# First tokens loaded first, start-up work turned into planned tasks, key rows in halves, value products in pairs of key blocks

## The chip, the cores and the metric

The kernel runs on one core of one Trainium2 chip. The metric is the device time of one execution in microseconds (us). Five engines run side by side from queues of their own, in the order in which their instructions were issued, and meet at semaphores: PE (TensorE) multiplies matrices, DVE (VectorE), ACT (ScalarE) and POOL (GpSimd) work on elements, and SP (SyncE) issues DMAs. PEld is PE's loading of weights, which overlaps its matmuls.

## The reference

For each of 8 sequences of 512 tokens of width 128 there are two layers, each of which adds to its input what it makes of the input's layer norm. Layer 0 is an attention with 16 heads of width 8. Layer 1 is a causal attention with normed queries and keys, followed by a router that picks 2 of 4 experts (small MLPs with hidden widths of 128 and 256); 32 of the 128 output columns take no part in it.

```
x = x + attn(_layernorm(x))      # zn = layernorm; qkv = zn @ w_qkv; softmax(q k / SCALING) v @ w_proj + b
x = x + ffn(_layernorm(x))       # causal attention, then
    moe = wts[:, 0:1] * o0 + wts[:, 1:2] * o1 + wts[:, 2:3] * o2 + wts[:, 3:4] * o3
```

All is float32. Scores are made of three bfloat16 parts of each query and key, six products of parts laid out as 48 rows beside each other, and two more rows that carry the negated maximum of the query's scores.

## The kernel before

**Attentions.** There are 16 attentions, 8 sequences by 2 layers, in the fixed order (0,0), (1,0), (0,1), (2,0), (1,1), ... (7,1), where (s, layer) names them. Each has a preparation and 16 steps; a step is one group of 4 heads with one block of 128 keys. The preparation makes queries and keys (`qk`), splits them into bfloat16 parts (`part1`, `part2`), and writes the parts as rows per token: ACT writes the rows of the queries (`parts_in_rows`), POOL those of the keys and the last part of the queries (its own `parts_in_rows`, L642 to L651). SP then turns the rows with 12 DMA transposes in three tasks of four (`rows` 0, 1, 2: first half of the keys, queries, second half of the keys; a half of `k_tok` holds every other head). `k_tok` is there once, all else of the rows twice (`SET`).

**One attention.** PE makes 64 `score` tiles, which DVE reduces to maxima (L926); POOL puts the maxima in the query rows (`max_rows`), and PE and ACT turn these again. PE then makes each step's scores a second time with keys as rows and the maximum taken off (`shifted`, L1116, two halves a step), ACT takes the exponential of each half into `probs` (L786), which has room for RING = 4 steps, and in layer 1 POOL clears what the mask forbids on the diagonal (L669). `values` (L1135) multiplies a step's four heads with the values: four float32 matmuls on four tiles of 32 columns of the array, 8 instructions in the profile. Four steps add up in the PSUM bank `pv`, which ACT then copies.

**PSUM.** Two `wide` tiles take turns for `qk`, `shifted` and the experts, three `small` ones for scores and the rest. A PE task waits until the tile it takes is free.

**The start.** Before any planned task SP issues 26 loads of weights, all on the semaphore `w_loaded` (L502 to L520), then its planned tasks, of which the first is the load of sequence 0's tokens (L532). PE waits for all weights, turns 31 blocks of them in 4 rounds (L1030) and makes three small tables; ACT and DVE copy the rounds to `wt`. POOL makes constants and then clears `q_tok`, `v_one` and `k_tok` (L586 to L593). The engines begin planned work after that.

**The order.** Class `Plan` writes the order of all planned tasks on every engine. Each task has a cost, tasks it comes after, and a rank: the longest way of costs from it to the end (`way`) plus an offset in us from the table `FIRST`, looked up under its name and under its name with its first argument after the sequence. Engine by engine, the plan runs time forward and begins the ready task of the highest rank. `AHEAD` and `FEED` raise scores (for DVE) and shifted scores (for ACT) where the fed engine would soon have none. The result is a static order; on the chip each engine follows it and waits where something is late.

## Time and profile before

| what | before |
| --- | --- |
| median of 3 runs | 1115.36 us (1114.59 to 1115.40) |
| the profiled execution, its time | 1114.57 us |
| its span in the trace | 1112.9 us |
| mean granted clock of TensorE | 0.964 of full speed |
| PE busy | 1004.4 us, 90% |
| DVE busy | 775.5 us, 70% |
| ACT busy | 759.0 us, 68% |
| POOL busy | 353.9 us, 32% |

The span runs from the first to the last instruction of the trace; 1.7 us of the execution's time lie outside it. Busy times are unions, so a busy PE may still hold a matmul that waits in its pipeline. In timeline rows below, the second number is the length of the merged row, "xN" counts its instructions, and the brackets give idle time before it and what ended it. A matmul row's end is modelled and reaches some 0.06 to 0.17 us past the start of the next one: for how long PE is taken, starts are compared.

### The profile page before, as it was taken

How to read it: one execution, taken by the hardware profiler on the slowest of the kernel's cores; microseconds unless marked ns; L12 is line 12 of the kernel's file. 1: busy time of each engine (PE TensorE's matmuls, PEld its weight loads, DVE VectorE, ACT ScalarE, POOL GpSimd, SP SyncE). 2: the span in 40 equal slices, each digit the busy share in tenths (PEclk: the TensorE clock that was granted, in tenths of full speed). 3: DMA queues.
4: the chain of work that ended last, by engine and by line, in shares of the span. 5: the costliest groups of instructions: out<-in, count | busy, mean ns of one | idle time of the engine just before them, and what ended most of it. 6: DMA issues, size and time to landing. Idle time of an engine off the chain costs nothing.

```text
span 1112.9 us, 19195 instructions
## 1 busy us (share of the span) xinstructions
PE 1004.4 (90%) x6722; PEld 509.5 (46%) x6834; DVE 775.5 (70%) x1791; ACT 759.0 (68%) x1086; POOL 353.9 (32%) x691
## 2 busy tenths in 40 slices
PE   2289997878999999999999999999999999899966
PEld 2233333433445544564455544554455535465434
DVE  1378884889878787868878787878776777525611
ACT  1247786548877788768877787868877687844742
POOL 7420022523324521533232431441252303341421
PEclk9569998989999999999999999999999999999969
DMA  3371006704260152406070334206060600070000
GB/s 92 64 148 26 1 11 114 124 1 72 43 114 11 33 93 31 94 1 123 1 124 1 71 54 72 54 11 114 2 114 1 121 4 2 1 123 1 11 1 10
DMA packets 215373, 58.09 MB, mean 52 GB/s; under 512 B 203881, under 2 KB 215278, under 8 KB 215278
## 3 DMA queue, kind: packets, MB, share of 16 engines
q1 hardware_dynamic: 215278, 56.85, 28.2%
q8 instruction: 56, 0.92, 0.4%
q14 instruction: 39, 0.32, 0.1%
HBM read 4.40 MB, written 2.10 MB: 6 GB/s over the span
## 4 chain that ended last, share of the span: by engine, by line
PE 73%; ACT 7%; issue 6%; DVE 5%; SPq 4%; POOL 2%; DMA 1%; POOLq 1%; DVEq 0%; ACTq 0%
PE pv L1135 15%; PE wide L1116 13%; PE small L1089 13%; PE wide L1179 12%; PE wide L1193 5%; ACT probs L786 4%; PE small L1041 4%; PE wide L1063 3%; PE small L1103 2%; DVE neg_max L926 2%; PE small L1092 2%; SPq L550 2%; SPq L545 2%; PE small L1156 1%; PE small L1073 1%
## 5 line engine op out<-in xcount | busy, mean ns | idle before, releaser
L926 DVE TENSOR_REDUCE neg_max<-small 128x1 f32<-128x512 f32 (+3 forms) x1024 | 554.3, 586 | 140.7 <-PE small L1092 93.2
L786 ACT ACTIVATE probs<-wide 128x1024 f32<-128x1024 f32 (+3 forms) x512 | 418.3, 864 | 95.1 <-PE wide L1116 50.6
L1089 PE MATMUL small<-k_t,q_t 128*128 128x512 bf16 (+3 forms) x950 | 297.3, 344 | 12.6 <-DVE neg_max L926 10.1
L1116 PE MATMUL wide<-q_t,k_t 128*128 128x512 bf16 (+3 forms) x986 | 253.3, 341 | 21.4 <-ACT probs L786 10.4
L1135 PE MATMUL pv<-probs,v_one 128*32 128x512 f32 (+3 forms) x2048 | 227.8, 524 | 1.9 <-POOL probs L669 1.3
L1089 PEld LDWEIGHTS small<-k_t,q_t 128*128 128x128 bf16 x1024 | 98.9, 98 | 216.7 <-issue 77.3
L660 POOL CAST q_tok<-neg_max 128x16 bf16<-128x16 f32 x64 | 16.4, 256 | 407.8 <-DVE neg_max L926 407.8
L669 POOL TENSOR_SCALAR_AFFINE_SELECT probs<-probs 128x256 f32<-128x256 f32 x256 | 103.1, 417 | 125.1 <-ACT probs L786 122.7
L1116 PEld LDWEIGHTS wide<-q_t,k_t 128*128 128x128 bf16 x1024 | 79.1, 98 | 112.5 <-ACT probs L786 50.7
L1092 PE MATMUL small<-mask_qk,id_b 128*128 128x128 bf16 x512 | 108.8, 221 | 3.0 <-issue 1.0
L777 ACT ACTIVATE q_t<-small 128x1024 bf16<-128x1024 bf16 x64 | 65.4, 1023 | 39.9 <-PE small L1103 39.7
L1135 PEld LDWEIGHTS pv<-probs,v_one 128*32 128x32 f32 x2048 | 42.5, 108 | 74.2 <-issue 56.6
L1179 PE MATMUL wide<-n_t,wt 128*128 128x512 f32 x144 | 71.2, 624 | 1.2 <-ACT room L820 0.8
L820 ACT ACTIVATE room<-wide 128x1024 f32<-128x1024 f32 x48 | 48.8, 1021 | 34.3 <-PE wide L1179 34.1
L1179 PE MATMUL wide<-room,wt 128*128 128x512 f32 x160 | 70.8, 594 | 1.3 <-ACT room L820 1.3
L1193 PEld LDWEIGHTS wide<-wt,room 128*128 128x128 f32 x512 | 58.4, 192 | 7.6 <-DVE room L1016 3.4
L1193 PE MATMUL wide<-wt,room 128*128 128x96 f32 x512 | 59.5, 276 | 1.9 <-ACT room L820 1.3
L1092 PEld LDWEIGHTS small<-mask_qk,id_b 128*128 128x128 bf16 x512 | 50.6, 99 | 21.1 <-issue 4.9
L1016 DVE TENSOR_TENSOR room<-wide,wts 128x768 f32<-128x768 f32 x16 | 15.3, 958 | 51.8 <-PE wide L1193 41.0
L1179 PEld LDWEIGHTS wide<-room,wt 128*128 128x128 f32 x160 | 29.6, 190 | 38.0 <-issue 29.8
L598 POOL TENSOR_TENSOR room<-room 128x384 f32<-128x384 f32 (+1 forms) x32 | 25.4, 793 | 62.4 <-DVE room L1016 60.2
L796 ACT ACTIVATE o_t<-pv 128x512 f32<-128x512 f32 x64 | 38.6, 604 | 9.0 <-PE pv L1135 8.1
(135 smaller groups left out, 1053.3 us busy)
## 6 DMA issues: line engine op xcount, KB each, us to landing
x<-in_L_attn_z_dram SPq DMA_DIRECT2D x8, 256.0 KB, 3.0
k_t<-k_tok SPq DMA_TRANSPOSE x128, 3.4
out_dram<-x SPq DMA_DIRECT2D x8, 256.0 KB, 2.3
q_t<-q_tok SPq DMA_TRANSPOSE x64, 3.4
room<-in_L_ffn_e_l_dram SPq DMA_DIRECT2D x2, 256.0 KB
room<-in_L_ffn_e_up_dram SPq DMA_DIRECT2D x2, 128.0 KB
room<-in_L_ffn_e_w_dram SPq DMA_DIRECT2D x2, 128.0 KB
room<-in_L_ffn_e_l_dram SPq DMA_DIRECT2D x2, 128.0 KB
```

What stands on the lines that cost most here:

```text
L669: nc.gpsimd.affine_select(out=diagonal, in_=diagonal, compare_op=ALU.is_ge, fill=0.0, base=0, pattern=[[0, 2], [1, P]], channel_multiplier ...
L777: nc.scalar.activation(flat(q_t[SET[s, layer]][:, 2 * g:2 * g + 2, :]), bank[:, :].bitcast(BF16), ACT.Copy).then_inc(free, 1)
L786: nc.scalar.activation(probs[:, step % RING, 2 * half:2 * half + 2, c0:], bank[:, :, c0:], ACT.Exp).then_inc(free, 1)
L820: ins = nc.scalar.activation(hid[target], bank[:, :, :], fn)
L926: ins = nc.vector.tensor_reduce(neg_max[:, SET[s, layer], qb, h:h + 1], bank[:, 0:width], AX.X, ALU.max, negate=True)
L1041: ins = nc.tensor.transpose(bank[:, P * k:P * (k + 1)], src(k), id_f[:, :])
L1089: ins = nc.tensor.matmul(bank[:, 0:width], q_t[SET[s, layer]][:, h // 2, P * qb:P * (qb + 1)], k_t[SET[s, layer]][:, h % 2, h // 2, 0:widt ...
L1092: ins = nc.tensor.matmul(bank[:, P * qb:width], id_b[:, :], mask_qk[:, :], start=False, stop=True)
L1116: ins = nc.tensor.matmul(bank[:, k, c0:], k_t[SET[s, layer]][:, k, pair, P * kb:P * (kb + 1)], q_t[SET[s, layer]][:, pair, c0:], start=Tru ...
L1135: ins = nc.tensor.matmul(pv[32 * j:32 * j + 32, c0:], v_one[SET[s, layer]][:, kb, GROUP * g + j, :], probs[:, step % RING, j, c0:], start= ...
L1179: ins = nc.tensor.matmul(bank[:, a, :], wt[:, at + len(srcs) * a + k, :], moving, start=(k == 0), stop=(k == len(srcs) - 1))
L1193: ins = nc.tensor.matmul(bank[:, b, OUTC * e:OUTC * (e + 1)], hid[source][:, a, tokens], wt[:, at + a, KEPT:], start=(a == 0), stop=(a == 1))
```

## The change

1. `load` of sequence 0 comes first on SP. The weights follow as two planned tasks: 10 small loads with the semaphore `first_loaded`, then 16 with `w_loaded`. The first layer's `wqkv` is readied by ACT after the first ten.
2. The turning of weights is five planned tasks `turn` on PE with their copies on ACT and DVE; who needs turned weights waits for these.
3. Clearing is planned: `clear_k` 0, 1 and `clear_v` 0, 1 on POOL, `clear_q` 0, 1 on DVE.
4. POOL's `parts_in_rows` becomes `k_rows` 0, `k_rows` 1 and `q_rest`. SP's first transposes wait for `k_rows` 0 alone, and a half of `k_tok` may be overwritten once its own transposes have landed.
5. `values` does two steps (two blocks of keys) in one task, and so waits for four halves of `probs`.
6. `FIRST`, `AHEAD` and `FEED` get new numbers, so the order changes everywhere.

```
-AHEAD = 1.2
-FEED = {"dve": 300.0, "act": 0.0}
+AHEAD = 0.8
+FEED = {"dve": 200.0, "act": 100.0}
-VALUES = ((1.0,) * 4, (1.0, 0.8, 0.58, 0.38))
+VALUES = ((1.85,) * 2, (1.65, 0.81))
...
+        do("sp", ("weights", 0), 3.6, ("sp", ("load", 0)))
+        do("sp", ("weights", 1), 9.0, ("sp", ("weights", 0)))
+        do("act", ("weights", 0), 1.0, ("sp", ("weights", 0)))
+        for u in range(W_SETUP):
+            do("pe", ("turn", u), 1.6, ("sp", ("weights", 1)), take="wide")
+            do("dve" if u % 2 else "act", ("turn", u), 1.2, ("pe", ("turn", u)), give=("turn", u))
...
+        for i in range(2):
+            do("pool", ("clear_k", i), 3.6, ("pool", ("clear_k", 0)) if i else None)
+            do("pool", ("clear_v", i), 2.1)
+            do("dve", ("clear_q", i), 2.2)
...
-        do("pool", ("parts_in_rows", s, layer), 6.4, ("act", ("part2", s, layer)), prior("sp", "rows", 2), same_set("sp", "rows", 1),
-           same_set("pe", "max_rows", GROUPS - 1))
-        do("sp", ("rows", s, layer, 0), 6.0, ("pool", ("parts_in_rows", s, layer)), same_set("pe", "shifted", STEPS - 1, 1))
+        for a in range(2):
+            do("pool", ("k_rows", s, layer, a), 2.45, ("act", ("part2", s, layer)), prior("sp", "rows", 2 * a),
+               None if before else ("pool", ("clear_k", 1)), ("pool", ("k_rows", s, layer, 0)) if a else None)
+        do("pool", ("q_rest", s, layer), 1.7, ("act", ("part2", s, layer)), None if before else ("dve", ("clear_q", SET[s, layer])),
+           same_set("sp", "rows", 1), same_set("pe", "max_rows", GROUPS - 1), ("pool", ("k_rows", s, layer, 0)))
+        do("sp", ("rows", s, layer, 0), 6.0, ("pool", ("k_rows", s, layer, 0)), same_set("pe", "shifted", STEPS - 1, 1))
...
-            do("pe", task, VALUES[layer][kb], (made, ("shifted", s, layer, i, 0)), (made, ("shifted", s, layer, i, 1)),
+            if i % 2 == 0:
+                continue
+            do("pe", task, VALUES[layer][kb // 2], *(("pool" if layer else "act", ("shifted", s, layer, j, half)) for j in (i - 1, i) for half in range(2)),
...
-FIRST = {"apply": -10, "att_t": 37, "down": 27, "expert": -118, "group_out": -50, "head_rms": 18, "load": -220,
+FIRST = {"apply": -114, "att_t": 22, "clear_k": 42, "clear_q": -105, "clear_v": 41, "down": 6, "expert": -274,
+         "part1": -59, "part2": -165, "parts_in_rows": 47, "project": 80, "q_rest": 41, "qk": -70, "res1": -223,
+         "route": -73, "router": 172, "rows": 147, "score": -49, "shifted": 22, "stats": -173, "store": 4,
+         ("shifted", 1): -41, ("stats", 0): -37, ("stats", 1): 56, ("stats", 2): 101, ("stats", 3): -10,
...
+                if name == "clear_k":
+                    nc.gpsimd.memset(k_tok[:, s, :, :, :, :].rearrange("p t h b r -> p (t h b r)"), 0.0)
+                    pool.drain()
+                    nc.gpsimd.memset(k_tok[:, s, :, :, s, MAX_ROW:MAX_ROW + 2].rearrange("p t h r -> p (t h) r"), 1.0)
...
+                    for i in (last - 1, last):
+                        for half in range(2):
+                            if layer:
+                                pe.wait_ge(masked, MASKED_BY["shifted", s, layer, i, half])
+                            else:
+                                freed(pe, ("shifted", s, layer, i, half))
...
+                    for i in (last - 1, last):
+                        g, kb = divmod(i, BLOCKS)
+                        c0, step = P * kb if layer else 0, STEP_AT[s, layer, i]
+                        for j in range(GROUP):
+                            ins = nc.tensor.matmul(pv[32 * j:32 * j + 32, c0:], v_one[SET[s, layer]][:, kb, GROUP * g + j, :],
+                                                   probs[:, step % RING, j, c0:], start=(kb == 0), stop=(kb == BLOCKS - 1),
+                                                   tile_position=(0, 32 * j))
+                        ins.then_inc(pv_done, 1)
```

## Rows read from the trace of the kernel before

**Rows 1.** Busy time per stretch: PE, PEld, DVE, ACT, POOL, then granted clock.
```profile
60.00:140.00 80.00, 76.00 (x417) 27.33 (x425) 68.85 (x119) 55.20 (x60) 8.52 (x21) 0.92 0.26 50
140.00:260.00 120.00, 96.12 (x619) 43.48 (x627) 92.08 (x226) 75.57 (x113) 44.65 (x84) 0.93 0.33 58
300.00:1000.00 700.00, 682.45 (x4773) 353.41 (x4852) 525.43 (x1217) 527.13 (x771) 230.86 (x464) 1.00 0.30 54
```
**Rows 2.** Groups by line: busy us, mean ns of one, idle before and its releasers.
```profile
L926 DVE TENSOR_REDUCE neg_max<-small 128x1 f32<-128x512 f32 (+3 forms) x1024 | 554.3, 586 | 140.7 <-PE small L1092 93.2 <-PE small L1089 34.0 <-remote 7.5
L786 ACT ACTIVATE probs<-wide 128x1024 f32<-128x1024 f32 (+3 forms) x512 | 418.3, 864 | 95.1 <-PE wide L1116 50.6 <-PE pv L1135 40.4 <-issue 0.2
L1135 PE MATMUL pv<-probs,v_one 128*32 128x512 f32 (+3 forms) x2048 | 227.8, 524 | 1.9 <-POOL probs L669 1.3
```
**Rows 3.** Timeline of 0 to 60 us: from the loads to the first normed tokens.
```profile
12.62 22.53 SPq L532 DMA_DIRECT2D x<-in_L_attn_z_dram  x2
...
15.69 6.49 PE L1030 MATMUL wide<-id_f,room 128*128 128x128 f32 x31 [15.69 <-DMA room<-in_L_ffn_e_out_dram]
...
24.00 0.87 DVE L857 BATCH_NORM_STATS2 bn<-x 128x6 f32<-128x128 f32 x4
...
25.48 0.20 POOL L598 TENSOR_TENSOR ms<-mv,eps 128x4 f32<-128x4 f32 x1 [4.42 <-DVE mv L860]
...
32.13 1.08 PE L1041 MATMUL small<-id_f,n 128*128 128x128 f32 x4 [9.45 <-DVE n L875]
```
**Rows 4.** The same timeline: POOL clears rows; the longest DVE copy.
```profile
3.24 3.52 POOL L587 MEMSET q_tok<- 128x4096 bf16 x1
...
6.69 1.81 POOL L588 MEMSET v_one<- 128x2048 f32 x1
...
13.64 6.93 POOL L589 MEMSET k_tok<- 128x8192 bf16 x1
...
19.40 1.22 DVE L830 COPY wt<-wide 128x1024 f32<-128x1024 f32 x1 [19.40 <-PE wide L1030]
```
**Rows 5.** Timelines of 0 to 80 us: key rows, transposes, first scores.
```profile
42.35 0.67 POOL L642 TENSOR_TENSOR k_tok<-rest,part 128x256 bf16<-128x256 f32 x1 [7.61 <-ACT part L749]
...
44.30 0.67 POOL L642 TENSOR_TENSOR k_tok<-rest,part 128x256 bf16<-128x256 f32 x1
...
46.38 5.46 SPq L550 DMA_TRANSPOSE k_t<-k_tok  x4
...
62.23 1.06 PE L1089 MATMUL small<-k_t,q_t 128*128 128x512 bf16 x2 [0.22 <-DMA k_t<-k_tok]
```
**Rows 6.** What PE's queue waited for before L1135: us, times.
```profile
  POOL probs L669: 12.1, 35
  ACT probs L786: 1.8, 5
```
**Rows 7.** Timeline of PE, 500 to 520 us: one step of values among scores.
```profile
508.01 0.38 PE L1089 MATMUL small<-k_t,q_t 128*128 128x512 bf16 x1
508.32 1.07 PE L1135 MATMUL pv<-probs,v_one 128*32 128x512 f32 x8
509.32 0.39 PE L1089 MATMUL small<-k_t,q_t 128*128 128x512 bf16 x1
509.55 0.60 PE L1041 MATMUL small<-id_f,o_t 128*128 128x128 f32 x4
```
**Rows 8.** Timeline of PE: first and last of the steps that stand together.
```profile
146.51 1.92 PE L1135 MATMUL pv<-probs,v_one 128*32 128x512 f32 x16
148.37 0.39 PE L1089 MATMUL small<-k_t,q_t 128*128 128x512 bf16 x1
...
1054.32 1.00 PE L1135 MATMUL pv<-probs,v_one 128*32 128x256 f32 x16
```
**Rows 9.** Busy time of PE on the tile pv per stretch, with its instructions.
```profile
60.00:140.00 80.00, 20.25 (x152) 0.92 0.26 50
...
300.00:1000.00 700.00, 162.03 (x1472) 1.00 0.30 54
```

More of the change, by code:

```diff
@@ L118, in tasks @@
                    past("act", "apply", s, 4, back=2) if w == 2 else None)
-            do("pool", ("res1", s), 2.6, ("dve", ("apply", s, 1)), chain("stats", 2))
+            do("pool", ("res1", s), 2.6, ("dve", ("apply", s, 1)), chain("stats", 2), ("dve", ("turn", W_SETUP)) if s == 0 else None)
             for w in range(3):
@@ L326, in head_block @@
+STEP_TASK = [("values", s, layer, i | 1) for s, layer in ATTENTIONS for i in range(STEPS)]
 def head_block(tile):
@@ L1042, in by_token, with weights @@
                 ins.then_inc(full, 1)
+            def weights(s, layer):
+                if s == 0 and layer == 0:
+                    pe.wait_ge(wqkv_ready, 1)
+                elif s == 0:
+                    for u in range(W_SETUP):
+                        freed(pe, ("turn", u))
             EXPERT_IN = ((E1_W1, 2, None), (E1_W2, 2, None), (E2_L1, 2, None), (E3_DOWN, 1, None), (E2_L2, 2, "h_l1"),
@@ L1049, in _ @@
                 task = (name, s, *args)
-                if name == "norm_t":
+                if name == "turn" and s < W_SETUP:
+                    pe.wait_ge(w_loaded, 16 * W_LOADS)
+                    bank, full = take(pe, task)
+                    for k in range(8 * s, min(8 * s + 8, NWT)):
+                        ins = nc.tensor.transpose(bank[:, k % 8 // 4, k % 4 * P:k % 4 * P + P], stage[:, k, :], id_f[:, :])
+                    ins.then_inc(full, 1)
+                elif name == "turn":
+                    pe.wait_ge(first_loaded, 16 * W_FIRST)
+                    bank, full = take(pe, task)
+                    nc.tensor.transpose(bank[:, 0:EXPERTS], gate_raw[:, :], id_f[0:EXPERTS, 0:EXPERTS])
+                    nc.tensor.matmul(bank[:, 128:128 + D + 2 * HD], ones_row[:, :], row[:, :], start=True, stop=True).then_inc(full, 1)
+                elif name == "norm_t":
                     w = args[0]
@@ L1058, in _ @@
                     freed(pe, ("norm_t", s, layer))
+                    weights(s, layer)
                     bank, full = take(pe, task)
```

294 lines of the change are left out of this document (149 added, 145 removed).

## The prediction

> **What bounds the kernel now.** The page's busy times come first: PE 90% of the span, DVE 70%, ACT 68% (the table above). A mean hides stages, so the table of stretches comes next [rows 1]. From 300 to 1000 us PE is busy for 682.45 of 700 us, DVE for 525, ACT for 527: there the kernel is as long as PE's work, and DVE and ACT have a quarter to spare. From 60 to 140 us it is 76.0 of 80. From 140 to 260 us PE idles 23.9 of 120 us: this is where the first causal attention and the third sequence are prepared, with little other work at hand. Then the groups by line: DVE's idle time before its maxima and ACT's before the exponentials end mostly on PE (L1092, L1089, L1116, L1135), while the idle time before PE's `values` is 1.9 us in all [rows 2]. PE is late and the others wait for it. So two things shorten this kernel: PE time taken out of the full stretches, and less time before the first score and at the turn near 140 to 260 us. The start is read from the timeline: PE's first work is at 15.69 us, when the last weight has landed, the first statistics are made at 24.00 us and the first score stands at 62.23 us [rows 3, 5].
>
> **Part 1, the start.** Before, tokens are issued at 12.62 us behind 26 weights, and DVE gets to them at 24.00 only because it first copies turned weights. PE turns the first normed tokens at 32.13 us [rows 3]. Now the tokens are the first load. The first ten weights are issued next: 26 take until 12.62 us today [rows 3], so ten and the tokens take some 5 us, no hindrance to work at 20 us. What decides is POOL, which makes the reciprocal root of each norm between two DVE steps (today the first at 25.48 us [rows 3]). POOL has the constants until 3.24 us, as now, and then the plan's order. The rank is way plus offset. `clear_k` has +42 and `clear_v` +41; `stats` of the first norm has -173 - 37 = -210. The first `stats` has a longer way than the clears: by some 11 us against `clear_k` 1 (two norms, `qk` and parts against one clear), by about 50 against `clear_v` 0 (rows, transposes and the first scores lie between), and by about 45 more (an attention's scores) against `clear_v` 1. That is my count with the plan's costs, and none comes near the 251 of the offsets. So all four clears stand before the first `stats`. Their price: 6.93 for `k_tok`, 2 x 1.81 for `v_one` [rows 4], some 0.2 for each of four short memsets and 0.5 for drains, estimated: 11.9 us. 3.2 + 11.9 gives 15.1, say 15.3 us for the first `stats` on POOL against 25.48: the chain to the scores begins 10.2 us earlier.
>
> On DVE the two `clear_q` may stand first. No row has a memset of DVE. POOL's of this size takes 3.52 us, and by DVE's 1.22 us for 1024 elements 4096 would take 4.9 us [rows 4], so two take 0 to 9.8 us. They end by 10.6 us, the statistics (0.87 and 0.4 us) by 12, under the cover of POOL's 15.3: I take them at nothing. The cover is gone only if POOL's clears come later, and then they cost up to 6 us. The Trainium skill, VectorE: DVE Perf Modes, section Zero memsets can be issued as uint32 (trn2), says that a memset takes one cycle per element whatever the type, and half of that for 2-byte zeros if issued as 4-byte words; at the 0.96 GHz of that page this is an estimate of 4.3 or 2.1 us each, and by either the sum stays as it is.
>
> The turning of weights needs all weights, some 0.4 us later than today's 15.69 because of the tokens' issue. It costs PE 6.49 us as now, and falls between 16 and 26 us, where PE has only the first `norm_t` (due at 32.13 - 10.2 = 21.9) and `qk`. One round is 1.6 us, so at worst 1.6 us is added to the chain if a round stands just ahead. I take zero. The copies move from before the chain to beside it: two on ACT of about 1 us could delay `qk`'s.
>
> **Part 2, halves of the key rows.** POOL's two halves begin at 42.35 and 44.30 us, and SP's first transposes at 46.38 [rows 5]. They now go at 44.4: 2.0 us. The queries' last part is ready at 47.5 in today's times, before four transposes of 5.46 us have been issued, so it stays covered. The first score goes from 62.23 to 62.23 - 10.2 - 2.0 = 50.0 us, **12.2 us** earlier. That wait ended on a transpose's landing, 0.22 us after PE had nothing else [rows 5]. In later preparations the 2 us count only where PE waits, at the turn of 140 to 260 us: between 0 and 3 preparations, 0 to 6 us; I take one, **2 us**. The tasks that are moved apart also let masks of layer 1 in between, which before stood behind 5.2 us of rows; the wait of PE for masks is 12.1 us in total [rows 6], so no more than that is to be had.
>
> **Part 3, two steps of values together.** From score to next task PE takes 0.23 us (509.32 to 509.55), but 0.31 into a step of values (508.01 to 508.32), and the step of 8 instructions holds it for 1.00 (to 509.32) [rows 7]. So a full step costs 1.00 + 0.09. Two full steps together hold it 148.37 - 146.51 = 1.86 [rows 8]. Apart: 2 x 1.09 = 2.18; together 1.86 + 0.09 = 1.95: **0.23 us** less. For the narrower pairs of layer 1 I take the same, since what is saved is the way out of one step and into the next, not columns; that is an estimate. The trace thus shows a price for going into values and out again. The Trainium skill, TensorEngine Tiling (Array Packing), section Key Properties, says that a change of tiling mode drains TensorE, and the trace agrees.
>
> There are 2048 instructions [rows 2], 256 steps, 128 pairs. 19 rows of 16 or 24 instructions, with 20 joints, show that today's order puts some together already; the first is at 146.51 and the last at 1054.32 us [rows 8]. 128 - 20 = 108 joints at 0.23 give 25 us of PE's time. It counts where PE is full: of the 256 steps, 19 (152 instructions) lie in 60 to 140 us, 184 (1472) in 300 to 1000 [rows 9], and I count 12 of the others, 84%: **21 us**. Elsewhere the saving widens an idle gap.
>
> What is added: a pair waits for four halves of `probs`, and in layer 1 for four masks. Behind it on PE stand scores and shifted scores, for which DVE and ACT wait. Meanwhile DVE has three tiles of 0.6 us and ACT two of 1.0 in PSUM, about the 1.86 us that the pair takes. So one pair starves neither for long, and both have a quarter of their time to spare.
>
> **Part 4, the new order.** `FIRST`, `AHEAD` and `FEED` change every engine's order. Today's order leaves 17.5 us idle in 300 to 1000 us and 23.9 in 140 to 260 [rows 1]. The new one can win a part of these or add as much; I take 0, with bounds of -12 and +12. The end, where one sequence's experts run alone, has the same tasks in a chain: 0.
>
> **Sum.** 1114.57 - 12.2 - 2 - 21 = 1079.4 in the profiled execution, which is 0.8 us under the median of the three runs: **1080 us**.
>
> **Rivals.**
> A. The clears do not hold the first norm. Then the chain begins when the tokens have landed, at about 4.5 us (the last weight, issued ahead of 12.62, had landed 3.1 us later; the first issue ends near 1.3 us) against 24.00 [rows 3]: 19.5 us in place of 10.2, or 1071; with some of part 4, 1058 to 1071. For it: only 0.2 + 1.0 us of POOL are needed per norm, twice. Against it: the offsets.
> B. PE's time saved does not show, because the chain of preparations (norms, parts, 12 transposes, maxima) sets the pace once PE is faster. Then the start's 12 us and a few us remain: 1095 to 1106. For it: the idle 23.9 us at 140 to 260 us. Against: 17.5 idle us in 700, spread thin.
> C. Slower: pairs wait. Each pair needs the last of four exponentials (0.86 us mean, about 1.0 for a full half [rows 2]) and PE's queue behind it stands. Today's single steps wait 12.1 + 1.8 us in all [rows 6], because an order with finer tasks has other work until the data is there. Let every pair wait s: the time is 1080 + 128 s, and from s = 0.29 it is above 1117. Half of an exponential, 0.5 us a pair, gives 1144. Against it: the plan knows the four halves, and PE has 1.7 us of shifted scores and 1.8 of scores per pair in layer 0 to put before it.
> D. The change does not do what it says at the start: clears, turning and copies eat what the earlier tokens bring, and only part 3 shows: 1092, inside the range.
>
> **How the numbers follow.** Forecast, 1070 to 1092 with D: 0.55. A, down to 1058: 0.16. B: 0.20. C: 0.07. Within 0.2%: 0.02. Bounds of part 4 and these reach from 1058 to 1104, which leaves out C, the upper edge of B and the lower edge of A, under 2 in 10. A difference of 0.2%, 2.2 us, is about what measurement can tell from no change. Faster has 0.91, same 0.02, slower 0.07.
>
> **What would show it.** Right: the first POOL `stats` near 15 us behind four clears; the first score near 50 us; L1135 in rows of 16 instructions, its busy time near 200 us in place of 227.8; PE still 97% busy from 300 to 1000 us with the repeating stretch some 2.5 us shorter per sequence. Wrong: idle before L1135 well over 14 us (C); PE under 95% busy in the middle (B); the first score near 41 us (A). If the time misses while these hold, it is part 4, and the idle time at 140 to 260 us tells by how much.

## The result, and the profile after

| what | before | after |
| --- | --- | --- |
| median beside each other on one chip | 1115.4 us (1114.59 to 1116.89, 5 runs) | 1106.85 us (1102.80 to 1107.46, 5 runs) |
| the profiled execution, its time | 1114.57 us | 1107.46 us |
| its span | 1112.9 us | 1105.7 us |

The ratio is 0.9913, with a 95% interval from 0.9899 to 0.9926: faster by 8.6 us. The forecast was 1080 us, 35 us faster, with a range from 1058 to 1104. The sign came true; the size missed by 27 us, and the time lies above the range.

The page of the kernel after: its line of busy times (PE, PEld, DVE, ACT, POOL), then groups by line (busy us, mean ns of one, idle before and its releaser).

```profile
PE 994.8 (90%) x6724; PEld 510.6 (46%) x6834; DVE 780.2 (71%) x1792; ACT 776.0 (70%) x1101; POOL 350.2 (32%) x690
...
L981 DVE TENSOR_REDUCE neg_max<-small 128x1 f32<-128x512 f32 (+3 forms) x1024 | 550.2, 585 | 161.2 <-PE small L1159 89.8
L836 ACT ACTIVATE probs<-wide 128x1024 f32<-128x1024 f32 (+3 forms) x512 | 413.7, 867 | 81.0 <-PE wide L1183 78.4
L1156 PE MATMUL small<-k_t,q_t 128*128 128x512 bf16 (+3 forms) x946 | 294.5, 345 | 25.5 <-DVE neg_max L981 19.3
L1183 PE MATMUL wide<-q_t,k_t 128*128 128x512 bf16 (+3 forms) x992 | 253.2, 342 | 24.4 <-ACT probs L836 15.2
L1204 PE MATMUL pv<-probs,v_one 128*32 128x512 f32 (+3 forms) x2048 | 206.6, 521 | 8.8 <-ACT probs L836 4.8
```

L1204 is the line of `values`, L1135 in [rows 2]: 206.6 us in place of 227.8. The 21 us are out of its busy time; the forecast said near 200 us. PE as a whole gave up only 9.6 us (1004.4 to 994.8): a busy matmul may hold a wait. The scores (L1156) now wait 19.3 us for `neg_max`, the maxima of DVE that free their PSUM tiles; in the same group of the kernel before (L1089) it was 10.1. DVE's own idle time before its maxima rose from 140.7 us [rows 2] to 161.2. So PE waits for DVE at some times and DVE for PE at others. These two numbers alone do not tell a bad order from a good one: they are nearly the same in e5 below, which is 26 us faster.

Busy time per stretch of the kernel after, columns as in [rows 1]:

```profile
60.00:140.00 80.00, 73.33 (x423) 29.28 (x430) 64.48 (x124) 54.19 (x69) 9.30 (x20) 0.95 0.17 34
140.00:260.00 120.00, 99.78 (x704) 46.81 (x716) 100.28 (x228) 83.13 (x115) 41.52 (x84) 0.97 0.43 75
300.00:1000.00 700.00, 667.00 (x4654) 349.67 (x4733) 518.85 (x1189) 529.00 (x757) 233.13 (x465) 1.00 0.30 54
...
1047.00:1105.00 58.00, 48.29 (x226) 29.81 (x224) 13.13 (x31) 23.30 (x34) 11.23 (x15) 0.97 0.03 10
```

From 300 to 1000 us PE idles 33.0 us; it was 17.5 [rows 1]. The stretch that the prediction called full is 95% full. From 140 to 260 us PE idles 20.2 us; it was 23.9.

Where on the way the time was won and lost is read from one row per attention: ACT copies `pv` out for the last time (`o_t<-pv`). These are the 1st, 4th and 16th of the 16 attentions, first of the kernel before, then of the kernel after (start us, us, engine, line, operation):

```profile
127.98 0.60 ACT L796 ACTIVATE o_t<-pv 128x512 f32<-128x512 f32 x1 [0.17 <-PE pv L1135]
...
323.56 0.60 ACT L796 ACTIVATE o_t<-pv 128x512 f32<-128x512 f32 x1 [0.60 <-PE pv L1135]
...
1063.33 0.60 ACT L796 ACTIVATE o_t<-pv 128x512 f32<-128x512 f32 x1 [1.25 <-PE pv L1135]
```

```profile
115.83 0.60 ACT L846 ACTIVATE o_t<-pv 128x512 f32<-128x512 f32 x1 [0.92 <-PE pv L1204]
...
305.96 0.60 ACT L846 ACTIVATE o_t<-pv 128x512 f32<-128x512 f32 x1 [0.94 <-PE pv L1204]
...
1046.54 0.60 ACT L846 ACTIVATE o_t<-pv 128x512 f32<-128x512 f32 x1 [0.72 <-PE pv L1204]
```

Differences of these starts, and the rest of the span, give four legs. The same table holds the experiments below, all from the same row of each:

| kernel (us) | to 1st | 1st to 4th | 4th to 16th | rest | span |
| --- | --- | --- | --- | --- | --- |
| before | 128.0 | 195.6 | 739.8 | 49.6 | 1112.9 |
| after | 115.8 | 190.1 | 740.6 | 59.2 | 1105.7 |
| e1, before with joined pairs | 130.4 | 199.5 | 761.0 | 49.9 | 1140.8 |
| e2, after with split pairs | 117.3 | 194.1 | 758.3 | 59.2 | 1128.9 |
| e3, before with the new start | 116.6 | 198.5 | 740.8 | 50.0 | 1105.8 |
| e5, after in another order | 115.6 | 184.7 | 723.1 | 58.2 | 1081.6 |
| e6, single steps in another order | 111.6 | 192.7 | 736.8 | 47.8 | 1088.9 |
| e12, e5 with other clears | 110.0 | 182.2 | 722.0 | 58.0 | 1072.2 |

From before to after: -12.2, -5.5, +0.8 and +9.6 us. The forecast had -12.2 for the start, -2 for the turn, -21 spread over the full stretches, and 0 at the end. Legs one and two came as forecast or better; leg three, where 21 us should have come out, gave nothing, and the end became longer. A part of that end is work moved there: PE is busy for 48.3 us of it, against 33.52 before:

```profile
1063.00:1112.90 49.90, 33.52 (x138) 20.22 (x130) 7.82 (x28) 15.13 (x26) 6.79 (x9) 0.80 0.02 6
```

So the middle lost 15 us of work to the end and became no shorter. The last two legs together took 789.3 us before and 799.7 after.

The start of the kernel after, timelines of several engines:

```profile
3.24 3.52 POOL L628 MEMSET k_tok<- 128x4096 bf16 x1
...
5.30 0.87 DVE L911 BATCH_NORM_STATS2 bn<-x 128x6 f32<-128x128 f32 x4
...
15.10 0.20 POOL L623 TENSOR_TENSOR ms<-mv,eps 128x4 f32<-128x4 f32 x1
...
21.66 0.66 PE L1085 MATMUL small<-id_f,n 128*128 128x128 f32 x4 [1.86 <-DVE n L929]
...
33.97 5.45 SPq L586 DMA_TRANSPOSE k_t<-k_tok  x4
...
47.31 0.60 PE L1156 MATMUL small<-k_t,q_t 128*128 128x512 bf16 x2
...
50.54 9.65 DVE L981 TENSOR_REDUCE neg_max<-small 128x1 f32<-128x512 f32 x16
```

The tokens' statistics are there from 6.6 us, and POOL gets to them at 15.10, behind its four clears (25.48 us in [rows 3]). First transposes at 33.97 (46.38 in [rows 5]); first score at 47.31 (62.23 in [rows 5]). DVE takes the first maximum at 50.54, since it makes `part1` of the second sequence first; it did so before as well, with the first maximum at 63.63: 13.1 us earlier. What stands last ahead of the first score on PE is in both kernels the second sequence's `qk` and `v` (before: until 62.02; after: until 47.21), and the first score starts 0.1 to 0.2 us later. So it follows that sequence's norm and not the transposes. The rows, before (the first two) and after:

```profile
60.10 1.92 PE L1073 MATMUL small<-wqkv,n_t 128*128 128x128 f32 x8
...
63.63 2.48 DVE L926 TENSOR_REDUCE neg_max<-small 128x1 f32<-128x512 f32 x4
...
43.59 3.62 PE L1129 MATMUL wide<-wqkv,n_t 128*128 128x256 f32 x8
```

### The profile page after: what moved, and what is told of

It is laid out like the page before. It is cut to its first block, busy times and chain, and to the rows that moved or that the text cites. A ratio compares the mean times of both kernels' runs of the same rounds, so it can differ in the third digit from the quotient of the medians.

```text
span 1105.7 us, 19260 instructions
## 1 busy us (share of the span) xinstructions
PE 994.8 (90%) x6724; PEld 510.6 (46%) x6834; DVE 780.2 (71%) x1792; ACT 776.0 (70%) x1101; POOL 350.2 (32%) x690
## 4 chain that ended last, share of the span: by engine, by line
PE 60%; ACT 13%; issue 12%; DVE 8%; POOL 3%; POOLq 2%; DVEq 1%; another core or an unknown queue 0%; SPq 0%; DMA 0%; ACTq 0%
PE pv L1204 13%; PE wide L1250 11%; PE wide L1183 10%; PE small L1156 9%; ACT probs L836 7%; PE wide L1264 5%; DVE neg_max L981 5%; PE small L1085 4%; PE small L1159 2%; PE wide L1129 2%; PE small L1170 1%; PE small L1225 1%; ACT q_t L827 1%; DVE y L929 1%; PE small L1140 1%
## 5 line engine op out<-in xcount | busy, mean ns | idle before, releaser
L981 DVE TENSOR_REDUCE neg_max<-small 128x1 f32<-128x512 f32 (+3 forms) x1024 | 550.2, 585 | 161.2 <-PE small L1159 89.8
L836 ACT ACTIVATE probs<-wide 128x1024 f32<-128x1024 f32 (+3 forms) x512 | 413.7, 867 | 81.0 <-PE wide L1183 78.4
L1156 PE MATMUL small<-k_t,q_t 128*128 128x512 bf16 (+3 forms) x946 | 294.5, 345 | 25.5 <-DVE neg_max L981 19.3
L1204 PE MATMUL pv<-probs,v_one 128*32 128x512 f32 (+3 forms) x2048 | 206.6, 521 | 8.8 <-ACT probs L836 4.8
L1156 PEld LDWEIGHTS small<-k_t,q_t 128*128 128x128 bf16 x1024 | 98.4, 98 | 199.7 <-DVE neg_max L981 78.4
L702 POOL CAST q_tok<-neg_max 128x16 bf16<-128x16 f32 x64 | 20.0, 313 | 308.1 <-DVE neg_max L981 307.6
L1204 PEld LDWEIGHTS pv<-probs,v_one 128*32 128x32 f32 x2048 | 55.3, 109 | 109.3 <-issue 87.9
L1250 PE MATMUL wide<-room,wt 128*128 128x512 f32 x160 | 73.5, 598 | 1.9 <-ACT room L870 1.7
L1264 PEld LDWEIGHTS wide<-wt,room 128*128 128x128 f32 x512 | 58.2, 192 | 4.0 <-issue 3.7
L1071 DVE TENSOR_TENSOR room<-wide,wts 128x768 f32<-128x768 f32 x16 | 15.3, 958 | 47.1 <-PE wide L1264 41.7
L679 POOL TENSOR_TENSOR k_tok<-rest,part 128x256 bf16<-128x256 f32 x32 | 21.3, 666 | 82.9 <-ACT part L795 82.9
L1085 PE MATMUL small<-id_f,o_t 128*128 128x128 f32 x256 | 39.7, 278 | 5.6 <-DVE neg_max L981 5.1
## 6 DMA issues: line engine op xcount, KB each, us to landing
room<-in_L_ffn_e_up_dram SPq DMA_DIRECT2D x2, 128.0 KB, 2.4
room<-in_L_ffn_e_w_dram SPq DMA_DIRECT2D x2, 128.0 KB, 2.3
room<-in_L_ffn_e_l_dram SPq DMA_DIRECT2D x2, 128.0 KB, 2.8
```

What stands on the lines that cost most here:

```text
L836: nc.scalar.activation(probs[:, step % RING, 2 * half:2 * half + 2, c0:], bank[:, :, c0:], ACT.Exp).then_inc(free, 1)
L981: ins = nc.vector.tensor_reduce(neg_max[:, SET[s, layer], qb, h:h + 1], bank[:, 0:width], AX.X, ALU.max, negate=True)
L1085: ins = nc.tensor.transpose(bank[:, P * k:P * (k + 1)], src(k), id_f[:, :])
L1156: ins = nc.tensor.matmul(bank[:, 0:width], q_t[SET[s, layer]][:, h // 2, P * qb:P * (qb + 1)], k_t[SET[s, layer]][:, h % 2, h // 2, 0:widt ...
L1204: ins = nc.tensor.matmul(pv[32 * j:32 * j + 32, c0:], v_one[SET[s, layer]][:, kb, GROUP * g + j, :], probs[:, step % RING, j, c0:], start= ...
L1250: ins = nc.tensor.matmul(bank[:, a, :], wt[:, at + len(srcs) * a + k, :], moving, start=(k == 0), stop=(k == len(srcs) - 1))
```

## The experiments

A joint is a place where two steps of `values` follow each other on PE's list; before has 21, after 129, so the 108 new ones of the prediction are right. Two questions were open: what each part is worth alone, and whether the missing 27 us are lost to pairs as such (rival C) or to the order (part 4). The search of e5, e6, e11 and e12 is this: begin with an existing order, move single tasks on their engine's list, and keep a move that makes the plan's simulated run shorter, with the plan's own costs and 0.23 us taken off a task of `values` that follows another. The kernel before ran beside each experiment, with medians from 1114.2 to 1115.8 us; where two experiments are set against each other, it is by their medians. Set against each other by their ratios to the kernel before, the distances come out up to 2.3 us different: after to e2 26.2 us in place of 24.6, after to e5 23.4 in place of 25.7.

**e1_join: pairs alone.** The kernel before; on PE's list the two steps of a pair are put together, where the second stood or up to 16 tasks ahead of it.

```
+        for s, layer in ATTENTIONS:
+            for i in range(0, STEPS, 2):
+                two, pe_order = [("values", s, layer, i), ("values", s, layer, i + 1)], plan.order["pe"]
+                at = pe_order.index(two[1]) - 1 - next(places)
+                others = [task for task in pe_order if task not in two]
+                plan.order["pe"] = others[:at] + two + others[at:]
```

> The kernel before with one edit: in PE's order the two steps of values of each pair stand next to each other; each pair stands at that place between its two old places (mostly 0 to 8 tasks ahead of the odd step's) at which the plan's costs give the shortest time. All else, the start and all other orders too, is as before. Theory P (the forecast's: PE's own time is what counts, 0.23 us for each of about 107 new joints, 25 us, 21 of them in full stretches): 1115 - 21 = 1094 us, busy time of L1135 near 206. Theory C (the pair takes away the fine order that kept DVE and ACT fed, and PE then waits for scores and banks to come free): no faster, 1115 to 1145 us, although L1135's busy time falls by the same 20 us.

Measured: 1140.29 us against 1114.21, ratio 1.0228 [1.0207, 1.0250]: 26 us slower. Its groups of PE:

```profile
L1096 PE MATMUL small<-k_t,q_t 128*128 128x512 bf16 (+3 forms) x953 | 298.5, 345 | 23.8 <-DVE neg_max L933 15.1
...
L1142 PE MATMUL pv<-probs,v_one 128*32 128x512 f32 (+3 forms) x2048 | 207.5, 521 | 2.3 <-POOL probs L676 1.4
```

The joints paid as promised, 207.5 us in place of 227.8, and the idle time before `values` is still only 2.3 us. The loss stands elsewhere: the scores' idle time went from 12.6 us to 23.8, and leg three from 739.8 to 761.0 us. DVE's idle time before its maxima rose from 140.7 to 168.1 us and ACT's before the exponentials from 95.1 to 112.7. This fits a PE that is on a pair while DVE and ACT run out of tiles; no run tests it apart. In an order made for single steps a pair costs more than it saves. The costs of the plan had it: when each engine's list is run through the plan's rules, with 0.23 us off for a step that follows another, before takes 1085.3 us and e1 1115.7.

**e2_split: the joints alone.** The kernel after, with a score between the two steps of 101 of its 128 pairs (the expectation says 100), and no other task moved.

```
-                    layer, last = args
+                    layer, last, part = args
...
-                    for i in (last - 1, last):
+                    for i in (last - 1 + part,):
...
+            elif pe_order and pe_order[-1][0] == "values" and pe_order[-2][0] == "values" and task[0] == "score":
+                pe_order.insert(-1, task)
```

> The changed kernel with one edit: between the two steps of 100 of the 128 pairs of values PE does one score (the one just ahead of or behind the pair), so that it goes out of values and in again; the waits ahead of the pair and all else stay. Theory P (PE's time is the bound): 100 x 0.23 = 23 us more, 1130 us. Theory C (PE loses more to waits for DVE and ACT than it saves, and has room): part of the 23 us is hidden by waits that are there anyway, 5 to 15 us more, 1112 to 1122.

Measured: 1131.44 us, ratio 1.0148 [1.0126, 1.0170], 24.6 us above the kernel after. Busy time of `values` is 227.5 us again:

```profile
L1216 PE MATMUL pv<-probs,v_one 128*32 128x512 f32 (+3 forms) x2048 | 227.5, 526 | 14.9 <-ACT probs L847 5.1 <-POOL probs L722 5.0 <-issue 3.3
```

24.6 / 101 = 0.24 us for each joint (0.26 by the ratios), against 0.23 in the prediction. The idle time before `values` is in it: it rose from 8.8 to 14.9 us, so 0.24 is more than the joint alone. The price is right within that, and in this order it counts in full. So pairs do not fail to save; something else takes the saving back.

**e3_start and e4_start_halves: the start alone, then the halves too.** Both have the tasks of after with single steps of `values`, in the order of the kernel before, kept as a stored list. The start's tasks are put in ahead: POOL's list begins with `clear_k` 0, 1 and `clear_v` 0, 1, and PE's with `turn` 4, 0, 1, `norm_t` of sequence 0, `turn` 2, 3. Nothing behind them is moved. In e3 the rows of the keys stay whole, by these lines, which e4 does not have:

```
                         sp.wait_ge(ktok_ready[1][layer], s + 1)
...
                         pool.wait_ge(kt_landed[0][SET[taken]], 16 * BLOCKS * USE[taken])
                         pool.wait_ge(kt_landed[1][SET[taken]], 16 * BLOCKS * USE[taken])
```

> The changed kernel's start alone: its loads, turning and clearing as planned tasks, but all other tasks in the order of the kernel before, with steps of values one by one and the key rows waited for as one. Theory S (the start brings what the maxima's start shows, 63.63 - 50.54 = 13.1 us, and the middle runs as it did): 1102 us, that is as fast as or faster than the whole change at 1106.9, so that pairs and new order together cost 4 us. Rival (the start's gain is lost in the turn at 140 to 260 us, where another chain ends last): 1108 to 1115 us.

> As e3_start, but with the halves of the key rows as in the changed kernel (the first transposes wait for the first half alone, a half of k_tok may be overwritten when its own transposes have landed). My step: 2 us at the first score and about 2 us at one later preparation, 1098 to 1101 us. Rival (the order was written for the whole and does not use the halves): within 1 us of e3_start.

Measured: e3 1105.22 us, ratio 0.9912 [0.9888, 0.9936]; e4 1104.84 us, 0.9911 [0.9883, 0.9938]. The start alone gives 9 us, between its two expectations: as much as the whole change. The halves give 0.4 us in the old order, which the spread of e4 (1102.61 to 1108.70) does not tell from nothing. Pairs and the new order together, from e4 to after, make 2.0 us more (0.2 by the ratios): nothing, although the saved joints are in that sum. Here too the plan's own costs had it: its figure for after (`span`) is 1094.2 us, and e3's order, with single steps, comes to 1094.7 by the same rules, although they charge two full steps 2.00 us and a pair 1.85.

**e5_pairs_reordered and e6_single_reordered: the order alone.** e5 has every task of after, its pairs and its costs, in an order found by the search; e6 the same with single steps, of which the search put 45 next to each other. The plan's `run` reads the order from a stored list:

```
     def run(self):
...
+        self.order, self.fills = eval(zlib.decompress(base64.b85decode("".join(ORDER))).decode())
```

> The changed kernel, all its tasks and its pairs of values, with other orders on the five engines: a local search moved single tasks up and down, and kept what made the plan's own time shorter (97 to 64 us above 1000 in its costs, where the changed kernel's order stands at 97). Theory O (pairs are worth their 0.23 us each, and it is the new order that lost it by making PE wait for DVE's and ACT's tiles): the changed kernel ran 8 us over the plan's figure, so 1073 us, with under 6 us of waits of PE per sequence in the middle. Theory C (a pair itself, with its wait for four halves, makes these waits, whatever the order): no faster than 1100.

> The same search for the same time, from e4_start_halves: steps of values are single tasks that may stand anywhere, with 45 of 256 next to each other. Theory O: 1057 + 8 = 1066 us, so that freely placed steps are as good as pairs. If pairs are what counts, it is slower than e5_pairs_reordered by the 80 joints it lacks at 0.23, 19 us: 1092.

Measured: e5 1081.16 us (1080.61 to 1083.35), ratio 0.9703 [0.9683, 0.9722]; e6 1091.25 us, 0.9787 [0.9764, 0.9810]. e5 is 8 us above its expectation. e5 in the same views (a stretch, then its line of busy times and groups):

```profile
300.00:1000.00 700.00, 673.44 (x4803) 358.28 (x4887) 525.56 (x1211) 538.64 (x782) 234.48 (x480) 1.00 0.31 53
```

```profile
PE 983.9 (91%) x6719; PEld 507.8 (47%) x6834; DVE 782.7 (72%) x1792; ACT 777.1 (72%) x1100; POOL 344.6 (32%) x690
...
L1156 DVE TENSOR_REDUCE neg_max<-small 128x1 f32<-128x512 f32 (+3 forms) x1024 | 553.7, 584 | 154.7 <-PE small L1334 85.6
...
L1331 PE MATMUL small<-k_t,q_t 128*128 128x512 bf16 (+3 forms) x941 | 286.7, 342 | 25.0 <-DVE neg_max L1156 18.3
L1358 PE MATMUL wide<-q_t,k_t 128*128 128x512 bf16 (+3 forms) x992 | 253.6, 340 | 21.3 <-ACT probs L1011 13.0 <-issue 1.3 <-ACT room L1045 1.2
L1379 PE MATMUL pv<-probs,v_one 128*32 128x512 f32 (+3 forms) x2048 | 205.7, 520 | 1.0 <-ACT o_t L1021 0.3 <-issue 0.3
```

The same tasks with the same costs run 25.7 us faster than after: of the 24.1 us of the span, 5.4 come from the second leg, 17.5 from the third, 1.0 from the end. PE's idle time before `values` fell from 8.8 us to 1.0, and its busy time from 994.8 to 983.9 us with the same work: from 300 to 1000 us, at full clock in both, it does 4803 instructions in 673 busy us, and in after 4654 in 667. So some of after's busy time is waiting. It is shown by this that pairs as such do not stand in the way, and that between two orders of the same tasks lie 26 us. e5 lands within 1.2 us of the forecast by luck: the forecast had 21 us for pairs and nothing for the order, and the search gains by itself. It takes single steps from 1104.8 (e4) to 1091.3 us (e6), 13.6 us, and from there to e5 are 10. The search thus gave more than half of the way, and pairs less than half of their 21 us.

e5 also loads ACT's tables 40 times, where after does so 41 times and before 26 (1.28 us each), and keeps the long end of 58 us; so neither the table loads nor the end set after apart from e5. Both may be in the 10 us between e6 and e5: e6 has 28 loads and an end of 47.8 us. By the plan e6 should have been shorter than e5 (1057 us against 1064), and was not. The plan charges a full step 1.00 us and a full pair 1.85, where the rows of before give 1.09 and 1.95 [rows 7, 8]; as an estimate, 256 x 0.09 - 128 x 0.10, this flatters e6 by some 10 of the 17 us. The rest is open.

**e8_whole_rows: the halves in the new order.** The kernel after, where SP's first transposes wait for both halves and POOL's rows for all transposes:

```
+                        sp.wait_ge(ktok_ready[1][layer], s + 1)
...
-                        pool.wait_ge(kt_landed[a][SET[taken]], 16 * BLOCKS * USE[taken])
+                        pool.wait_ge(kt_landed[0][SET[taken]], 16 * BLOCKS * USE[taken])
+                        pool.wait_ge(kt_landed[1][SET[taken]], 16 * BLOCKS * USE[taken])
```

> The changed kernel with the halves of the key rows undone: SP's first transposes wait for both halves, and POOL writes a half only when both halves of the last preparation have landed; all orders stay. POOL does q_rest between the halves in this order, so the first score comes 1.95 + 1.3 = 3.2 us later. By my step: 3 us at the start and up to 3 at the turn, 1110 to 1113. Rival (covered elsewhere): within 1.5 us of 1106.9.

Measured: 1114.36 us (1110.60 to 1115.17), ratio 0.9987 [0.9974, 1.0000]: 7.5 us above after by the medians, 8.3 by the ratios; 1110 to 1113 was expected. In the old order the halves were worth 0.4 us. In this one `q_rest` stands between the halves, so undoing them moves the first transposes by 3.5 us (33.97 to 37.47), and the legs lose 0.7, 2.5 and 4.0 us. A part that is worth nothing in one order is worth 7.5 us in another that leans on it: parts do not add up across orders.

**e10_tokens_last: the title of the change.** The kernel after with the load of the first tokens put back behind the weights.

```
+        plan.order["sp"].remove(("load", 0))
+        plan.order["sp"].insert(2, ("load", 0))
```

> The kernel after with the load of the first tokens put back behind all loads of weights on SP. Theory (POOL's four clears hold the first norm until 15.1 us whatever the tokens do): the tokens land near 16 us, DVE's first statistics end near 17.5 and POOL's root follows at 17.5 in place of 15.1, so the time is that of after plus 1 to 3 us, 1108 to 1110. Rival (it is the load of the tokens that brings the start's gain): the gain of 9 us goes, 1114 to 1117.

Measured: 1107.32 us, ratio 0.9928 [0.9911, 0.9944], 0.5 us above after by the medians and 1.7 by the ratios; 1108 to 1110 was expected. Its start:

```profile
14.99 0.20 POOL L638 MEMSET v_one<- 128x64 f32 x1
...
16.69 0.87 DVE L913 BATCH_NORM_STATS2 bn<-x 128x6 f32<-128x128 f32 x4 [11.48 <-DMA x<-in_L_attn_z_dram]
...
18.10 0.20 POOL L625 TENSOR_TENSOR ms<-mv,eps 128x4 f32<-128x4 f32 x1 [2.91 <-DVE mv L916]
```

The first root, POOL's step of the first norm, moves from 15.10 to 18.10 us, and 0.5 to 1.7 us of that reach the end. So most of the start's gain does not come from the early tokens: POOL's clears hold their norm. It is put down to the weights' turning, whose copies stood ahead of the first statistics on DVE until 24.00 us [rows 3]; that is read from the trace, and no run puts the turning back alone.

**e7_early and e9_dve_clears: is the start's second half to be had?** e7 takes the norm out from behind the clears: POOL's clears stand between the roots, and PE turns weights after the first `qk`.

```
+        moved("pool", [("clear_v", 0), ("stats", 0, 0), ("clear_k", 0), ("stats", 0, 1), ("clear_k", 1), ("res1", 0), ("stats", 1, 0),
...
+        moved("pe", [("turn", 4), ("norm_t", 0, 0), ("v", 0, 0), ("qk", 0, 0), ("turn", 0), ("turn", 1), ("turn", 2), ("turn", 3)])
...
+        moved("dve", [("clear_q", 0), ("clear_q", 1), ("stats", 0, 0), ("turn", 4), ("apply", 0, 0), ("stats", 0, 1), ("apply", 0, 1),
```

> The changed kernel with one edit at the start: POOL makes the first norm's root behind clear_v 0 alone, the other clears stand between and behind the two roots, and PE, ACT and DVE do the first sequence's norm_t, v, qk and parts ahead of the turning of weights. By my step (clears hold the norm until 15.1 us) PE turns the first tokens at about 14.5 us in place of 21.7. The first maxima wait on DVE for the second sequence's part1, which gets 4 to 5 us earlier. If the start is carried to the end: 1102 us. Rival (later waits swallow it, as 4 of 13 us were lost in e3_start): 1104 to 1107.

Measured: 1111.96 us (1110.13 to 1114.78), ratio 0.9972 [0.9960, 0.9983]: 5 us slower than after, where 5 us faster was expected and 1104 to 1107 was the rival. Its timeline says why the first norm is not as early as it should be:

```profile
8.03 3.52 POOL L641 MEMSET k_tok<- 128x4096 bf16 x1
...
8.32 3.87 DVE L942 TENSOR_SCALAR z<-x,mv,rstd 128x128 f32<-128x128 f32 x4
...
14.98 3.51 POOL L641 MEMSET k_tok<- 128x4096 bf16 x1
15.06 4.08 DVE L942 TENSOR_SCALAR n<-z,mv,rstd 128x128 f32<-128x128 f32 x4 [1.47 <-POOL rstd L671]
```

Four normalizing steps of DVE take 1.11 us in after, and here 3.87 and 4.08: they end at 12.19 and 19.14 us, both 0.65 us after POOL's memset has ended (11.55 and 18.49). These steps do not get done while POOL clears. Not all of DVE stands still: its first statistics in after run beside a clear and take 0.87 us. The norm is at PE at 19.20 us all the same, ahead of after's 21.66; that e7 is slower comes later, where the first maximum stands at 56.78 us (50.54 in after) behind the second sequence's `part1`. e9 tests the clears: nearly the same early order (`clear_v` 1 comes earlier on POOL, and a few tasks of ACT and DVE are moved), but the clears of `k_tok` on DVE.

```
-                    nc.gpsimd.memset(k_tok[:, s, :, :, :, :].rearrange("p t h b r -> p (t h b r)"), 0.0)
+                    nc.vector.memset(k_tok[:, s, :, :, :, :].rearrange("p t h b r -> p (t h b r)"), 0.0)
```

> The kernel after, with the same early first norm, first queries and keys ahead of the turning of weights as in e7_early, but with the two clears of k_tok on DVE (between its norm steps), so that no long clear of POOL runs beside DVE's normalizing steps. Theory (POOL's memset holds up DVE's float32 steps from SBUF): the first two normalizing steps take 1.1 us each in place of 3.87 and 4.08, the first normed tokens reach PE near 13 us (19.20 in e7_early, 21.66 after), the first maxima come 5 us or more ahead of e7_early's 56.78, and the time is 1099 to 1105. Rival (what was lost in e7_early came from its order alone, for example from the late turning of weights): the steps' durations do not matter, and the time stays at 1107 to 1113.

```profile
7.63 0.93 DVE L1106 TENSOR_SCALAR z<-x,mv,rstd 128x128 f32<-128x128 f32 x4
...
11.34 1.80 POOL L804 MEMSET v_one<- 128x2048 f32 x1
11.43 2.37 DVE L1106 TENSOR_SCALAR n<-z,mv,rstd 128x128 f32<-128x128 f32 x4 [0.92 <-POOL rstd L828]
...
13.85 1.12 PE L1262 MATMUL small<-id_f,n 128*128 128x128 f32 x4 [6.35 <-DVE n L1106]
...
14.17 1.76 DVE L1063 MEMSET k_tok<- 128x2048 uint32 x1 [0.37 <-issue]
```

Measured: 1106.71 us, ratio 0.9917 [0.9899, 0.9935], 5.3 us faster than e7, but level with after and 1.7 us above the expected range. The 5.3 us hold those moved tasks too. The mechanism held: without a clear beside it the first step takes 0.93 us, the second, which ran beside the 1.80 us clear of `v_one`, took 2.37, and again ended 0.66 us after it. The first normed tokens are at PE at 13.85 us in place of 19.20, the first maximum at 51.50 in place of 56.78. That is no earlier than after's 50.54: the first maximum waits for the norm of the second sequence, and DVE made that late here. An early first norm alone buys nothing.

**e11 and e12: both together.** Clears of `k_tok` on DVE, pairs and halves, and orders searched anew on this start.

> Tasks, pairs and halves of after, k_tok cleared on DVE as in e9_dve_clears, and orders on all engines searched anew from that of e5_pairs_reordered (by the plan's costs 2.4 us shorter than that one); both clears of v_one stand where DVE has no normalizing step. Theory (part of e5's start was lost to POOL's memsets beside DVE's float32 steps, about 15 us of DVE's time at 6 to 42 us, of which 3 to 5 us reach the end): 1075 to 1079. Rival (the middle sets the time and the start gives nothing more, as with e9_dve_clears against after): 1079 to 1082.

> The same kernel with another result of the same search (by the plan 0.35 us shorter), in which one clear of v_one stands beside DVE's second normalizing step. Theory: as e11_pairs_dve_clears plus 1 us for the collision, 1076 to 1080. It also shows how far two orders that the plan's costs hold to be alike differ on the chip; rival: by more than 3 us.

Measured: e11 1074.89 us (1074.45 to 1075.90), ratio 0.9638 [0.9623, 0.9652]; e12 1073.19 us (1072.09 to 1073.97), 0.9618 [0.9602, 0.9634]. e12:

```profile
300.00:1000.00 700.00, 678.68 (x4861) 357.48 (x4860) 527.22 (x1220) 539.28 (x779) 231.80 (x475) 1.00 0.30 51
```

Both beat the two kernels that were compared, by 42 and 34 us for e12. e12 was expected to be 1 us slower than e11, at 1076 to 1080, for a clear of `v_one` beside a normalizing step, and is 1.7 faster: that collision decides nothing here. Against e5, leg one is 5.6 us shorter and leg two 2.5 (115.6 to 110.0, 184.7 to 182.2): most of e12's gain is the start's. By the plan's costs the two orders are less than half a us apart, on the chip 1.7. With the same sizes of tasks the plan's costs rank orders about that closely in this one pair; with different sizes, e5 and e6, they were wrong by 17 us.

## Why the prediction was right or wrong

**Part 1, the start: right, for the first norm.** POOL's first `stats` was said to stand behind all four clears at 15.3 us and stands at 15.10; the first `norm_t` was due at 21.9 and is at 21.66. Of the 10.2 us of this term 9.0 reach the end when the rest of the order stays (e3). The two `clear_q` of DVE take 1.76 us each and lie under POOL's clears, at nothing. One reason in it was hardly needed: that the tokens come first matters by 0.5 to 1.7 us (e10). Rival A did not come: the clears hold the norm. Behind the norm the step was wrong: the first score was to follow the transposes, at 50.0 us, and follows the second sequence's norm, at 47.31. That leg one is 12.2 us shorter, the figure forecast for the first score, is chance: the first score came 14.9 us earlier and the first maximum 13.1.

**Part 2, the halves: right where it was read, wrong at the end.** POOL begins with the rows 10.4 us earlier (42.35 to 31.95) and SP with the transposes 12.4 (46.38 to 33.97): 2.0 us, as forecast. But in after the first score does not wait for them; with the halves undone it does (50.97 us in e8, 47.31 in after). Of the 4 us of this term e4 shows 0.4 in the old order, e8 7.5 in that of after.

**Part 3, the joints: the price right, the net saving wrong.** 0.23 us a joint was read from three rows; e2 measured 0.24 to 0.26, and L1204 fell by 21.2 us. What failed is "So one pair starves neither for long", and with it the 21 us as a net saving. It compared mean durations, 1.86 us of a pair against three tiles of 0.6 and two of 1.0, and took it that the tiles are full when a pair begins. e1 shows the cost where the order is not made for pairs: 26 us slower in place of 21 faster.

**Part 4, the new order: the step that failed.** It was taken at 0 with bounds of -12 and +12, from the idle time that the order before leaves, and simply added to Part 3. The two terms together were to give 21 us and gave nothing (e4 to after: 2.0 us slower): this is 23 of the 27 us that are missing. They cannot be parted in one way only. With the joints undone, after's order is 26.6 us slower than the old one (e2 against e4), and the pairs then win back 24.6; in the old order the pairs cost 26 us (e1), and the new one takes that back. By either way the term of the order is outside its bounds, and with the same tasks and costs the order of after stands 25.7 us behind that of e5. The bounds were the wrong kind: they asked how much idle time could be won or added, but a plan that ranks tasks by a table of offsets can lose the whole value of another part, and the trace of before, whose order had been made for single steps, gives no measure of that. The plan does: run through its own rules, it has 1094.2 us for after and 1094.7 for the old order with the new start, no gain. The sign that the prediction named for this case did not serve: the idle time at 140 to 260 us fell, from 23.9 to 20.2 us. The prediction itself had the warning, among the reasons for rival C: finer tasks leave an order other work until the data is there.

**Rival C** had the mechanism: pairs wait, 1080 + 128 s. After is s = 0.21 by that formula, e1 is s = 0.37 ((1140.3 - 1114.2 + 21) / 128), e5 0.01. It had 7% because it was counted only from s = 0.29, where it turns slower than before; between 0 and 0.29 no case stood. That its formula can be solved for s does not show that pairs wait that long. And its sign was put in the wrong place: "idle before L1135 well over 14 us". That idle time is 8.8 us in after and 2.3 in e1, the slowest of all, since the waits fall on the scores that follow (L1156). **Rival B**'s sign, PE under 95% in the middle, was nearly met (95.3%) and its time of 1095 to 1106 was the closest, but if the chain of preparations had to set such a pace, e5, which has the same preparations, could not have gone to 1081. That their place in after's order costs time is not excluded.

What stays open: how the 26 us between the orders of after and e5 part between waits for DVE's tiles, for ACT's, and work put in a bad place. The groups of waits differ by single microseconds (scores on `neg_max` 19.3 in after, 18.3 in e5), and the rest lies inside busy matmuls, where this trace does not part work from waiting. No run changed the offsets of `FIRST` one at a time.

## What to carry to other kernels

When a change makes tasks coarser and a plan reorders them, forecast the two together: the saving per task is only the upper end, and what the order makes of it can be as large with the other sign. Test them apart at once, with the old order plus each part, and with the new tasks in a second order; here the first showed that the start alone was the whole gain, and the second that the order was worth 26 us with pairs, 14 with single steps, and the pairs some 10. Look at the plan's own time as well, before and after: here it had no gain for pairs and order. Name the sign of a starved engine at those who take the freed tiles, not at the task that has grown.

## What the runs showed of the hardware that was not expected

- **A memset of POOL holds up DVE's normalizing steps.** Four `TENSOR_SCALAR` of 128x128 float32 from SBUF take 1.11 us, and beside a memset of POOL they end some 0.65 us after it in all three cases (3.87, 4.08 and 2.37 us above). DVE's own memset of 1.76 us (at 3.44 us, in after) and its statistics of 0.87 us (at 5.30) keep their length beside a memset of POOL. The Trainium skill, SBUF — State Buffer, section SBUF: two separate sides, says that DVE and GpSimd share a pair of ports which is "an exclusive lock, not a bandwidth split", held for the whole instruction, and which DVE wants for operations in a two-port mode; the traces of e7 and e9 agree in that the steps wait for the end of the memset. No trace shows the mode in which they ran.
- **DVE clears twice as fast as POOL.** 128x4096 bfloat16 take 3.52 us on POOL and 1.76 on DVE, where the trace shows it as 128x2048 uint32. The prediction had 0 to 4.9 us from the nearest rows; its estimate from the Trainium skill, VectorE: DVE Perf Modes, section Zero memsets can be issued as uint32 (trn2), was 4.3, or 2.1 in 4-byte words, and the measurement decides.
- **The first `qk` in half the time.** After, PE turns weights until the first `qk`, and its 8 matmuls take 1.89 us at 24.25, at a granted clock of 1.00 (2.4 GHz). The second sequence's, after a pause of PE, take 3.62 us at 43.59, at 0.50 (1.2 GHz). In e7, where PE was idle for 11.68 us ahead of the first norm and turns weights behind `qk`, the first `qk` takes 3.49 us (3.24 in e9), although the record of the clock reads 1.00 there too. So in this stretch the granted clock does not account for the length; what goes with the short one is that PE had been at work just before. Turning beside the chain is thus worth 1.6 us there, against e7. The rows, two of after and two of e7:

```profile
24.30:25.90 1.60, 1.60 (x10) 1.42 (x9) 0.00 (x0) 0.60 (x1) 0.07 (x1) 1.00 0.16 47
43.60:47.00 3.40, 3.40 (x9) 2.35 (x8) 0.00 (x0) 0.60 (x1) 0.00 (x0) 0.50 1.19 195
...
23.11 3.49 PE L1142 MATMUL wide<-wqkv,n_t 128*128 128x256 f32 x8
...
23.10:26.50 3.40, 3.40 (x11) 2.67 (x10) 0.00 (x0) 0.60 (x1) 0.00 (x0) 1.00 0.25 71
```
